# Which engine adds the third pair of square roots: GpSimd in place of VectorE

## The diff under test

GpSimd adds the roots of chunk 2 too, between its splits of the row maxima of chunks 0 and 1 (in the first step behind its first two sums), and VectorE adds those of chunks 3, 4 and 5. `ZP` is the number of GpSimd's sums in a batch and `ZV = NC_ - ZP` that of VectorE's. Of GpSimd's four waits on `z_ok` the last is gone; the other three stand as they did, with `ZV` 3 in place of 4.

```diff
-    ZP = 2
+    ZP = 3
     ZV = NC_ - ZP
...
# GpSimd, first step
                     add_roots(s, par, 0)
                     add_roots(s, par, 1)
+                    add_roots(s, par, 2)
                     values(s, par, True)
...
# GpSimd, every other step
                     add_roots(s, par, 0)
                     add_roots(s, par, 1)
                 split_max(b, bpar, 0)
+                if work:
+                    add_roots(s, par, 2)
                 split_max(b, bpar, 1)
                 if build:
                     pool.wait_ge(z_ok, s * ZV + 1)
...
                 split_max(b, bpar, 4)
                 if build:
-                    pool.wait_ge(z_ok, s * ZV + 4)
                     lower(s + 1, EUC, 2, 4)
                 split_max(b, bpar, 5)
...
# VectorE
                     square(b, bpar, 2)
-                    add_roots(s, par, 2)
                     top(2)
                     square(b, bpar, 3)
                     add_roots(s, par, 3)
```

## The computation

```python
inner = -einsum(q_hyp[..., :1], k_hyp[..., :1]) + einsum(q_hyp[..., 1:], k_hyp[..., 1:])
mdot = jnp.maximum(-inner, 1.0 + 1e-06)
dist = jnp.arccosh(mdot)          # the kernel: log(sqrt(w/2) + sqrt(w/2 + 1)), w = mdot - 1, and factors
scores_hyper = -(dist * dist) / curv_k
scores = (1.0 - alpha) * scores_euclid + alpha * scores_hyper
attn = jax.nn.softmax(jnp.where(causal, scores, -jnp.inf), axis=-1) * spike_mask
y = jnp.einsum('bhts,bhsd->bhtd', attn, v)
```

## The kernel as it stood

| | us |
|---|---|
| median of 3 executions | 898.27 (896.47 to 909.38) |
| profiled execution, its own time | 900.06 |
| its span, first to last instruction | 898.0 |
| VectorE busy | 740.6 (82%) |
| TensorE busy (matmuls) | 629.4 (70%) |
| GpSimd busy | 593.0 (66%) |
| ScalarE busy | 591.3 (66%) |
| granted TensorE clock, mean | 0.872 of full speed |

### Its profile

The page is one execution under the profiler, slowest core; times in us unless marked ns, Lnnn a source line. Parts: engine busy times, 40 slices in busy tenths (PEclk is TensorE's granted clock), DMA queues, the critical chain, the costliest instruction groups (busy, mean ns, idle before and its releaser), DMA issues. The chain is left out here.

```text
span 898.0 us, 17015 instructions
## 1 busy us (share of the span) xinstructions
PE 629.4 (70%) x5246; PEld 501.9 (56%) x5246; DVE 740.6 (82%) x2387; ACT 591.3 (66%) x879; POOL 593.0 (66%) x1099
## 2 busy tenths in 40 slices
PE   2654138787778879879889888697698260788860
PEld 1332006666667667667667676576598150688760
DVE  5559898989999999999999999989776552278882
ACT  3555497887987987987977977968434310266551
POOL 5484367778778878878878778755333567037675
PEclk9888559999999999999999999989999555799985
DMA  3022003113112211111131121120500017655500
GB/s 113 0 47 47 0 0 49 24 24 49 24 26 30 42 26 30 34 34 24 28 45 24 25 49 24 25 48 1 128 1 1 21 63 246 185 161 166 164 23 22
DMA packets 87272, 46.62 MB, mean 52 GB/s; under 512 B 70011, under 2 KB 78718, under 8 KB 87184
## 3 DMA queue, kind: packets, MB, share of 16 engines
q1 hardware_dynamic: 84368, 39.12, 19.6%
q0 software_dynamic: 2816, 6.43, 2.0%
HBM read 21.12 MB, written 8.16 MB: 33 GB/s over the span
## 5 line engine op out<-in xcount | busy, mean ns | idle before, releaser
L1684 DVE SCALAR_TENSOR_TENSOR za<-za,acb 128x256 f32<-128x256 f32 (+1 forms) x512 | 202.0, 458 | 1.9 <-POOL acb L644 1.9
L1695 DVE CUSTOM_DVE_ANT_0 za<-score,za 128x256 f32<-128x256 f32 (+1 forms) x512 | 148.1, 352 | 2.6 <-DVE za L1684 1.3
L1000 PE MATMUL yps<-pt,vone 128*72 128x128 f32 x1024 | 137.2, 292 | 0.0
L919 PE MATMUL score<-opd 32*128 32x256 f16 (+1 forms) x1024 | 79.3, 253 | 81.9 <-DVE zb L1662 80.7
L1000 PEld LDWEIGHTS yps<-pt,vone 128*72 128x72 f32 x1024 | 124.7, 155 | 8.6 <-issue 4.4
L1662 DVE TENSOR_SCALAR zb<-score 128x1024 f32<-128x1024 f32 x96 | 113.8, 1215 | 14.1 <-PE score L919 14.1
L978 PE MATMUL tra<-ident,za 128*128 128x128 f32 x768 | 119.7, 280 | 0.0
L685 POOL TENSOR_TENSOR za<-za,zb 128x1024 f32<-128x1024 f32 x32 | 75.0, 2364 | 60.1 <-DVE za L1684 33.1
L1391 ACT ACTIVATE zb<-zb 128x1024 f32<-128x1024 f32 x96 | 101.5, 1057 | 3.0
L973 PE MATMUL tra<-mrow,pick 128*128 128x256 bf16 (+1 forms) x512 | 75.5, 252 | 38.8 <-ACT pt L1343 16.5
L1336 ACT ACTIVATE za<-za 128x1024 f32<-128x1024 f32 x96 | 101.5, 1062 | 0.0
(11 more groups left out here) (253 smaller groups left out, 1355.7 us busy)
## 6 DMA issues: line engine op xcount, KB each, us to landing
za<-in_w SPq DMA_DIRECT2D x40, 256.0 KB, 3.5
za<-rows_d SPq DMA_DIRECT2D x40, 132.0 KB, 2.3
rows_d<-vec SPq DMA_DIRECT2D x9, 132.0 KB, 2.2
out_x<-zb,za POOLq DMA_INDIRECT x40, 2.4
xin<-in_x SPq DMA_DIRECT2D x1, 512.0 KB, 4.8
opd<-stk SPq DMA_TRANSPOSE x32, 4.2
rows_d<-big,zb POOLq DMA_INDIRECT x32, 2.6
big<-in_wo SPq DMA_DIRECT2D x1, 256.0 KB
```

What stands on the lines that cost most here:

```text
L919: last = nc.tensor.matmul(bank2[:, col:col + width], opd[32 * r:32 * r + 32, par, kind, 0, tt, g, :], opd[32 * r:32 * r + 32, par, kind, 1 ...
L1000: last = nc.tensor.matmul(yps[0:YW, col:col + P], vflat[:, par, t, first:first + YW], weights_of(b, k)[:, n, :], start=(k == 0 and n == 0) ...
L1684: last = V.scalar_tensor_tensor(v, v, acb[:, par, tt * H + h:tt * H + h + 1], v, ALU.mult, ALU.mult)
L1695: last = V.tensor_tensor_reduce(out=v, in0=bank2[:, col:col + width], in1=v, scale=1.0, scalar=-3.0e38, op0=ALU.add, op1=ALU.max, accum_ou ...
```

## On the chip

The kernel now needs 5.4% more time.

| | before | after |
|---|---|---|
| median, us | 897.37 | 949.75 (945.35 to 951.14) |
| ratio, 95% interval | | 1.0536 [1.0453, 1.062]: slower |
| profiled execution, us | 900.06 | 945.35 |
| its span, us | 898.0 | 943.6 |

A forecast was written before the change was run, and what follows sets the result against it. The prediction took a TensorE-ScalarE loop, as long as VectorE's 34.26 us batch, as a bound that VectorE's saving cannot shorten. Losses of 1.8 us in 14 batches make 25 us: 898 + 25 = 923; predicted 922 us, between 896 and 937.

The forecast's parts named there:

- What VectorE saves can't shorten the batch: Attention batch: ScalarE and TensorE close a loop as long as VectorE's 34.26 us, so VectorE's saving cannot shorten it.
- without a gap: TensorE in that loop: runs with no idle from the turn of the first maxima through 412.34 to the fifth turn.
- GpSimd's sum makes the second split late: GpSimd's 2.34 us sum ahead of the second split: split ends near 412.7, not 411.53; TensorE starts some 0.5 us late.
- VectorE would be ahead: VectorE's sums: 1.13 us less a batch, minus some port contention; if VectorE sets the pace, 0.8 us gain each, 886 us.
- The shifted wait: GpSimd's operand piece behind the second split waits for a later VectorE sum: 1.0 to 1.5 us more a batch for TensorE.

## Afterwards

### Why the direction was right and the size was not

The forecast was 922 us, slower, with a range up to 937; measured were 949.75. The main cause is a wait that was left with its old number: GpSimd's operand piece behind the second split waited for VectorE's first counted sum, which was chunk 2's and long done, and is now chunk 3's. In the changed kernel GpSimd stands 3.4 us at it in each of 13 batches. With this wait and its neighbours changed alone, and all work left where it was, the kernel is 2.6% slower (927.5 against 902.3 us, 2.18 us in most batches); with the waits alone set back in the changed kernel, 1.0% of the 5.4% is left (912.9 against 902.3 us). The two make 3.7% of the 5.4%; what the rest is stays open, and the intervals allow that part of it is noise.

Point by point:

- *What VectorE saves can't shorten the batch, since ScalarE and TensorE close a loop of 34.26 us of their own.* Right. With the sum of chunk 2 left out altogether, VectorE was busy 31.55 us of a batch that still took 34.20, no batch was shorter than 34.2, ten of 14 were longer, and the kernel was 0.7% slower, not faster. VectorE is busy 99% of a batch before (33.98 of 34.26 us), and this says nothing about whether taking work from it shortens anything: a second loop was as long. (The loop was not quite without a gap, as the forecast had it: between its turns of the first and second maxima TensorE waited 0.43 us for ScalarE.) Nor was all of it work: with the waits alone changed, VectorE did the same in 32.56 busy us.
- *GpSimd's sum makes the second split late, some 0.5 us for TensorE.* The place was right. The split ended 1.32 us later, where 1.2 was forecast, and TensorE turned it 0.88 us later. But with the waits set back, moving the sum behind that split left the kernel at 0.9% over the kernel before, as it was with the sum ahead of it (1.0%), so the late second split is not what the sum's price hangs on. With the sum behind it the third split is late in its place, so a share of lateness stays open.
- *VectorE would be ahead, with 1.13 us saved less some contention in its squares.* Wrong, and the first term that was mis-sized: I had allowed about 0.3 us for contention. VectorE's four squares beside GpSimd's sum took 3.76 us in place of 1.67, a loss of 2.09 us. The sum of chunk 3 so started 0.80 us later in the batch than before (12.56 us after GpSimd's first pair of sums in place of 11.76), where the forecast had it about 0.9 us earlier. This is probably also what the change costs once the waits are set back, as VectorE is then busy 34.9 to 35.1 us of a batch of 35.5 to 35.6 us; no run took the contention away by itself.
- *The shifted wait costs TensorE 1.0 to 1.5 us a batch, beside the 0.5 us before it.* The mechanism was right and named as the likelier larger one; this size was the other that was off. The waits changed alone cost 2.18 us in most batches, and on top the contention pushed the awaited sum back: the operand piece started 13.9 us after the pair of sums, where the forecast had 12.1 and the kernel before 9.1, and TensorE turned the third maxima 4.1 us later than before. Together a middle batch grew by 3.4 to 3.5 us in place of the 1.8 forecast, and the 14 batches by 44.2 us in place of 25 (3.15 us each on average).

One square shows the contention by its length. In the changed kernel, the shortest, median and longest (ns) of three squares of chunk 2, and of all VectorE's squares:

```profile
L1686 DVE SCALAR_TENSOR_TENSOR za<-za,acb x3: 479/481/2567, 396.0 to 396.8; 128x256 f32<-128x256 f32 x3
...
L1686 DVE SCALAR_TENSOR_TENSOR za<-za,acb x372: 329/472/2574, 156.5 to 589.6; 128x128 f32<-128x128 f32 x96, 128x256 f32<-128x256 f32 x90
```

One square took 2567 ns where its neighbour took 481, and GpSimd's sum beside it took 2.58 us, from 396.47 to 399.05: the square, which started at 396.8, was not slowed by a share, it stood until the sum was over. With the sum moved behind the second split, a square that started 0.95 us into a sum of 2.37 us took 1.69 us, and so also ended some 0.3 us after the sum. The Trainium skill, page SBUF — State Buffer, states in its section Who interferes with whom that a VectorE instruction with two SBUF inputs contends with a GpSimd instruction that reads SBUF. Its section SBUF: two separate sides states that whichever of the two starts first has the shared ports for the whole instruction and the other fully blocks. The trace agrees with both: the square that came second took 2567 ns beside a sum of 2.58 us. It goes the other way round too: a 128 x 4 operation of GpSimd that takes 0.20 us took 1.47 us while VectorE's 1.22 us sum ran (406.82 to 408.29 against 407.01 to 408.23).

### What to carry to other kernels

When work moves from one counted engine to another, rewrite every wait on that count by what it stood for, also those that carry no data: GpSimd's operand pieces read nothing of VectorE's sums, and a wait that had cost nothing became 3.4 us a batch. Before taking work off the busiest engine, follow the other engines once around a batch; if they close a loop of the same length, the relief is worth nothing. And price a GpSimd sum by what VectorE does beside it: here 2.58 us of GpSimd's time for 1.13 us of VectorE's came with 2.09 us lost in VectorE's squares.

### What the hardware showed that was not expected

- A GpSimd sum of two 128 x 1024 f32 operands in SBUF holds up a VectorE square with two SBUF operands until it is over (2567 ns in place of 481), while VectorE's score additions, with one operand in PSUM, kept their 0.28 to 0.29 us for 128 columns beside GpSimd's first pair of sums.
- Less work made the kernel 0.7% slower (908.8 against 902.3 us). With the sum left out, in a batch of 35.56 us, TensorE was idle 2.40 us ahead of its turns of the scores, the granted clock was 0.68 in the 4.9 us after it, and four 128-column transposes took 1.06 us where others of the same batch took 0.61. In a batch of 34.20 us of the same run TensorE was idle 1.43 us at that place and the clock stood at 1.00 behind it; its low stretch had come earlier (0.57 over 4 us). In the kernel before, the low clock fell on 404 to 409 us (0.66), with a wait of TensorE for ScalarE of 0.43 us still behind it. That the low clock's place makes the difference is read from these batches and was not tried by itself. The Trainium skill, page TensorE: Matmul & The Clock Gate, section on the HAM clock gate, gives 1.2 GHz for an idle array and 2.4 GHz for a busy one; the two durations, 1.06 and 0.61 us, agree with two such levels.
- The same idle stretch costs more or less by where the low clock falls. In the changed kernel a batch in which TensorE had the low clock ahead of its wait for the third maxima took 37.8 us (TensorE waited 1.68 us); one in which it came behind the wait (0.66 over 5.00 us, TensorE busy throughout) took 39.05 us (it waited 3.17 us). This too is read from two batches.
